# A winner search on the upper 16 bits of each word, in three gathered stages, with the open columns settled on whole words

## The chip, the cores and the metric

The kernel runs on the 8 cores of one Trainium2 chip, without any exchange between them. The time is the device time in microseconds of the slowest core. Each core has five engines: TensorE (PE), VectorE (DVE), ScalarE (ACT), GpSimd (POOL) and SyncE (SP), and 16 DMA engines that all queues share.

## The reference

A graph attention layer over 8192 nodes with 128 features and 4 heads:

```python
h = max(layernorm(x), 0)
proj = einsum('nf,hfo->hno', h, W)
scores = leaky_relu(s_src[:, :, None] + s_tgt[:, None, :])
attn = softmax(adj[None, :, :] + scores, axis=1)
vals = einsum('hij,hjo->hio', attn, proj) + h
out = x + elu(vals).mean(axis=0)
```

adj is 8192 x 8192 in fp32 (268 MB). About one entry in a thousand and the whole diagonal are drawn from 0.05 to 1e9; the rest is 0. The scores are small beside that. So the softmax over a column is, except for entries very close together, a one at the column's largest entry and zeros elsewhere. A core has 1024 rows of adj. For each of the 8192 columns it has to know whether the column's maximum lies in its own rows, and in which of them; then row j of h is added to the sum of that own row. If a doubt is left in any column (two entries within a gap of 528), a flag is set and the core runs a general path that computes the softmax in full.

## The kernel before

Each core gets adj turned (a column is a contiguous row in HBM) and cut into pieces by rows of adj: `own` (its 1024), `first`, `second0`, `second1` (1024 each), `third` and `fourth` (2048 each), all fp32. Column j lies in partition j // 64, tile j % 64.

- Own stage (VectorE, with loads that SP issues): 32 chunks of 1 MB, ring of 5; a `tensor_reduce` (L619, `own_max`) gives the maximum of each column in 8 blocks of 128. After each group of 16 tiles `mark_own` marks the columns whose own maximum is not below the diagonal's entry.
- Packing: marked columns are put into a list without gaps. TensorE counts ranks (L477, L478), `place` (VectorE, L711 to L722) makes the one-hot places and the carried numbers, TensorE moves them (L482), `decode` (VectorE, L740 to L760) turns them into indices and bounds. A list has 128 columns a tile.
- Narrow stage: GpSimd issues an indirect DMA (L374, a gather) for each tile of a list: 128 rows of 1024 words. ScalarE compares them with each column's own maximum in one pass, a sigmoid with a sum (L545). `first` has 8 tiles a list and 4 lists, `second0` and `second1` 6 tiles and 4 lists each. The columns that `second0` beats are left out of `second1` (L401, L404 on GpSimd).
- Deep stage: two lists of 8 tiles against `third`, two lists of 6 against `fourth`, 2048 words a column. Odd tiles go to VectorE (a reduce, L819), even ones to ScalarE. Beside `third`, the block of 128 own rows that has the maximum is gathered, and `near_best` (L849) finds the row in it. The rows of x of the last lists are gathered and normalized by VectorE (L766 to L790).
- Sum: a one-hot over the own rows (L867) times h, by `win` (L883), goes to TensorE (L492).
- Tail: projection by W (L502), elu, mean over the heads, output.

The order on each engine is the order in which its block is written. Rings tie them: SP loads chunk n when chunk n - 5 is reduced; a gather waits until its buffer is compared. The numbers are in `build_program`: sizes of lists, ring depths, `NARROW` (the order of the narrow lists) and `DEEP_BY_VECTOR`.

## Time and profile before

| | before |
|---|---|
| time, median of 3 runs | 350.75 us (350.6 to 350.94) |
| span of the profiled execution (core 7, the slowest) | 350.3 us |
| spans of the 8 cores | 336.4 to 350.3 us |
| VectorE, ScalarE, GpSimd, TensorE busy | 226.1, 161.1, 171.1, 53.8 us |
| moved by DMA | 99.40 MB, mean 284 GB/s |
| granted TensorE clock, mean of core 7 | 0.991 |

Busy time is the time in which an engine has an instruction in work. A gather counts as busy while GpSimd makes its descriptors, not while the bytes move. In the rows, a line number is that of the kernel before; `arena` is the one tensor in SBUF in which all buffers lie; `[x <-Y]` says how long the engine was idle before the row and what ended it.

### The profile page before, as it was taken

To read this page: it belongs to the slowest core of one execution; us is meant where nothing else is said; L and a number is where in the kernel's file an instruction comes from. 1 tells how busy PE (TensorE), PEld (TensorE's weight loads), DVE (VectorE), ACT (ScalarE), POOL (GpSimd) and SP (SyncE) were. 2 spreads that over 40 slices of the span, in tenths; PEclk is the share of its full clock that TensorE was granted. 3 is DMA by queue.
4 is the path that set the end of the run, shared out by engine and by line. 5 is a ranking of instruction groups with operands and counts; after the bars stand their busy time and mean duration, and the time that the engine had idled before them with its cause. 6 is when DMAs were issued, how large, how long until landed. Compare 5 with 4: busy or idle time off the path is not lost.

```text
span 350.3 us, 1654 instructions; the slowest of 8 cores (336.4 to 350.3 us)
## 1 busy us (share of the span) xinstructions
PE 53.8 (15%) x247; PEld 25.6 (7%) x247; DVE 226.1 (65%) x541; ACT 161.1 (46%) x223; POOL 171.1 (49%) x202
## 2 busy tenths in 40 slices
PE   2100010010000010001000000010000000869990
PEld 1000000000000010001000000010000000324340
DVE  4965999690199998497003750166333999999774
ACT  5920002122408412377889869932332403576161
POOL 9910027007115038477576777777770472670052
PEclk9999999999999999999999999999999999998998
DMA  7999999999999999999999998899999669877001
GB/s 225 318 326 318 350 312 282 317 330 330 326 324 332 319 334 331 330 320 340 319 317 297 309 305 255 246 275 324 321 308 347 208 166 385 286 261 285 2 17 52
DMA packets 23878, 99.40 MB, mean 284 GB/s; under 512 B 4769, under 2 KB 7330, under 8 KB 16492
## 3 DMA queue, kind: packets, MB, share of 16 engines
q0 software_dynamic: 16448, 64.31, 57.0%
q1 hardware_dynamic: 5696, 34.08, 28.7%
q10 hardware_dynamic: 1716, 0.82, 1.0%
q14 instruction: 14, 0.11, 0.1%
q8 instruction: 4, 0.07, 0.1%
HBM read 107.52 MB, written 0.52 MB: 308 GB/s over the span
## 4 chain that ended last, share of the span: by engine, by line
DMA 34%; DVE 32%; POOL 12%; issue 11%; PE 6%; another core or an unknown queue 2%; ACT 2%; DVEq 0%; POOLq 0%
DMA arena<-first,arena 15%; DVE arena L619 12%; POOL arena L374 12%; DMA arena<-own 9%; PE bank L492 5%; DMA arena<-third,arena 4%; DMA arena<-second,arena 4%; DVE arena L719 3%; DVE arena L867 2%; DVE arena L819 2%; DMA arena<-diag 2%; DVE arena L722 1%; DVE arena L1019 1%; ACT arena L545 1%
## 5 line engine op out<-in xcount | busy, mean ns | idle before, releaser
L545 ACT ACTIVATE arena<-arena 128x1024 f32<-128x1024 f32 (+2 forms) x97 | 122.4, 1263 | 105.4 <-DMA arena<-first,arena 29.7
L619 DVE TENSOR_REDUCE arena<-arena 128x16 f32<-128x2048 f32 x32 | 77.1, 2835 | 16.1 <-DMA arena<-own 16.1
L374 POOL DMA_INDIRECT arena<-first,arena x32 | 33.3, 1040 | 75.6 <-DVE arena L750 68.0
L374 POOL DMA_INDIRECT arena<-second,arena x48 | 51.3, 1069 | 32.1 <-DVE arena L750 17.4
L477 PE MATMUL bank<-arena 128*128 128x9 bf16 (+2 forms) x12 | 2.3, 193 | 217.4 <-DVE arena L630 123.0
L819 DVE TENSOR_REDUCE arena<-arena 128x1 f32<-128x2048 f32 (+1 forms) x14 | 29.5, 2106 | 7.8 <-DMA arena<-third,arena 6.0
L678 DVE SCALAR_TENSOR_TENSOR arena<-arena 128x8 f32<-128x8 f32 (+1 forms) x10 | 1.7, 165 | 38.1 <-ACT arena L545 37.9
L492 PE MATMUL bank<-arena 128*128 128x512 f32 x48 | 22.9, 634 | 3.2 <-DVE arena L883 2.0
L545 ACT ACT_TABLE_LOAD x4 | 5.1, 1283 | 39.6 <-DMA arena<-first,arena 39.5
L374 POOL DMA_INDIRECT arena<-x,arena x12 | 12.7, 1062 | 16.4 <-DVE arena L750 13.4
L719 DVE TENSOR_TENSOR arena<-arena 128x1024 bf16<-128x1024 uint32 (+2 forms) x12 | 19.9, 1662 | 0.0
L374 POOL DMA_INDIRECT arena<-third,arena x16 | 16.2, 1015 | 4.3 <-issue 4.3
L374 POOL DMA_INDIRECT arena<-own,arena x16 | 16.0, 1002 | 4.3 <-issue 4.3
L545 ACT ACTIVATION_READ_ACCUMULATOR arena<-arena 128x1 f32 x97 | 18.1, 186 | 0.0
L374 POOL DMA_INDIRECT arena<-fourth,arena x12 | 12.1, 1009 | 11.9 <-DVE arena L750 8.4
L477 PEld LDWEIGHTS bank<-arena 128*128 128x128 bf16 x12 | 1.3, 105 | 220.4 <-DVE arena L630 125.4
L904 DVE CAST arena<-arena 128x64 bf16<-128x64 f32 x1 | 13.9, 13944 | 5.2 <-POOL arena L364 5.2
L482 PE MATMUL bank<-arena 128*128 128x56 bf16 (+1 forms) x136 | 8.0, 220 | 56.4 <-DVE arena L722 50.5
L693 DVE TENSOR_TENSOR arena<-arena 128x6 f32<-128x6 f32 x4 | 0.7, 164 | 22.4 <-ACT arena L545 22.4
L467 POOL TENSOR_TENSOR arena<-arena 128x256 f32<-128x256 f32 x6 | 4.4, 728 | 21.6 <-DVE arena L1019 21.6
L579 ACT ACTIVATE arena<-arena 128x2048 f32<-128x2048 f32 x8 | 14.5, 1896 | 0.0
L905 DVE CAST arena<-arena 128x64 bf16<-128x64 f32 x1 | 14.0, 13962 | 0.0
(135 smaller groups left out, 204.2 us busy)
## 6 DMA issues: line engine op xcount, KB each, us to landing
arena<-own SPq DMA_DIRECT2D x32, 1024.0 KB, 13.6
arena<-second,arena POOLq DMA_INDIRECT x48
arena<-x ACTq DMA_DIRECT2D x1, 512.0 KB, 26.2
arena<-first,arena POOLq DMA_INDIRECT x32
out<-arena SPq DMA_DIRECT2D x4, 128.0 KB, 2.3
arena<-W ACTq DMA_DIRECT2D x1, 256.0 KB, 20.7
arena<-third,arena POOLq DMA_INDIRECT x16
arena<-own,arena POOLq DMA_INDIRECT x16, 18.7
```

Of the source, the lines that this page charges most:

```text
L374: pool.indirect_dma_start(to, None, rows, bass.IndirectOffsetOnAxis(index, 0), bounds_check=last, oob_is_err=False).then_inc(landed, 16)
L467: pool.tensor_tensor(two_sb[b], m_sb[b][:, 0:2, :], m_sb[b][:, 2:4, :], ALU.add).then_inc(e_two, 1)
L482: mm = pe.matmul(slots_ps[:, 0:slots * C], at_lo[:, t, :], carried_of(tiles, slots)[:, t].rearrange("p k c -> p (k c)"), start=(t == 0), s ...
L492: mm = pe.matmul(agg_ps[u][:, :], h_listed[:, n, :], hot[n][:, u * 512:(u + 1) * 512], start=(n == 0), stop=(n == NL - 1))
L545: return act.activation(rows, rows, ACT.Sigmoid, bias=start, scale=STEEP, accum_out=reached)
L579: act.activation(ring_d[b], zero.to_broadcast([P, DEEP]), ACT.Copy).then_inc(c_ring_d, 1)
L619: dve.tensor_reduce(own_sub[:, n * CHUNK:(n + 1) * CHUNK, :], ring_a[n % RA].rearrange("p t (s i) -> p t s i", s=SUB), AX.X, ALU.max).then ...
L719: step(dve.tensor_tensor(at_lo[:, 0:tiles, :], lo_i[:, 0:tiles].unsqueeze(2).to_broadcast([P, tiles, P]), iota_lo.unsqueeze(1).to_broadcas ...
L819: dve.tensor_reduce(top_d[:, n:n + 1], ring_d[n % RD][:, 0:vector_columns(n)], AX.X, ALU.max).then_inc(d_top, 1)
L867: dve.tensor_scalar(hot[n], iota_own, winner[:, n:n + 1], None, ALU.is_equal).then_inc(l_hot, 1)
L904: step(dve.tensor_copy(pay_own[:, :, 0], part_at.to_broadcast([P, NT])))
L905: step(dve.tensor_copy(pay_own[:, :, 1], iota_t))
```

## The change

The host also cuts each fp32 word of adj in two and hands over the upper 16 bits as bf16 tensors: `own_upper`, `first_upper` (2048 rows of adj), `second_upper` (2048), `third_upper` (3072). The whole words stay in `own`, `rest0` (4096) and `rest1` (3072). The search runs on the upper halves, and what they can't tell is marked as open.

```diff
-    FT, ST = 8, 6
+    FT, ST = 8, 5
-    TT, LT = 8, 6
+    TT = 7
+    ND = NP * TT
+    NL = ND + 1
-    BATCHES = [(0, 3), (3, 6), (6, 7), (7, 9), (9, 10), (10, 11), (11, 12)]
+    BATCHES = [(0, 4), (4, 7), (7, 10), (10, 12), (12, 14)]
-    CHUNK = 2
+    CHUNK = 4
-    RA, RN, RD = 5, 14, 8
+    RA, RN, RD = 4, 16, 6
+    DEEP_BY_VECTOR = {3, 6, 9, 11, 13}
```

The own stage folds 4 tiles a chunk with two-input maxima in place of a reduce; the host has put the 8 blocks so that halves can be folded onto each other:

```diff
-                def own_max(g, k):
-                    dve.tensor_reduce(own_sub[:, n * CHUNK:(n + 1) * CHUNK, :],
-                                      ring_a[n % RA].rearrange("p t (s i) -> p t s i", s=SUB), AX.X, ALU.max).then_inc(a_top, 1)
+                def own_halves(g, k):
+                    dve.tensor_tensor(half_1, rows[:, :, 0:w], rows[:, :, w:2 * w], ALU.max).then_inc(a_top, 1)
+                    dve.wait_ge(a_top, n + 1)
+                    step(dve.tensor_tensor(half_2, half_1[:, :, 0:w // 2], half_1[:, :, w // 2:w], ALU.max))
+                    after_steps()
+                    step(dve.tensor_tensor(half_3[:, k * CHUNK:(k + 1) * CHUNK, :], half_2[:, :, 0:w // 4],
+                                           half_2[:, :, w // 4:w // 2], ALU.max))
```

ScalarE's compare takes its scale from memory (a power of two made in `decode` from the exponent of the own maximum), so that one step of bf16 is 16 in the sigmoid's argument. A sum of 0.3 or more means beaten, a small one means open. Some tiles go to VectorE, folded and reduced:

```diff
+                            act.activation(ring_n[k % RN], ring_n[k % RN], ACT.Sigmoid, bias=start[:, n:n + 1],
+                                           scale=scale[:, n:n + 1].bitcast(F32), accum_out=reached[:, n:n + 1]).then_inc(n_sum, 1)
+                def deep_max(n):
+                    rows, w = ring_d[n % RD], THIRD // 2
+                    dve.wait_ge(d_in[n % RD], 16 * (n // RD + 1))
+                    step(dve.tensor_tensor(rows[:, 0:w], rows[:, 0:w], rows[:, w:2 * w], ALU.max))
...
+                    step(dve.tensor_reduce(top_d[:, n:n + 1], rows[:, 0:w // 4], AX.X, ALU.max))
```

GpSimd gathers for each of the 14 deep tiles the row of `third_upper`, the block and x together. It takes the square roots too (a power of -0.5), and ScalarE normalizes with a relu. The columns that are still open after the third stage go into one more list of 128, which is decided on whole words:

```diff
+                gather_second(3)
+                pool.wait_ge(c_ring_d, RD)
+                gather_deep(0)
+                gather_deep(1)
+                roots(2)
+                pool.wait_ge(idx_rs, 1)
+                gather(own_r, own, idx_r, r_in[0])
+                gather(rest_r[1], rest1, idx_r, r_in[2])
+                gather(rest_r[0], rest0, idx_r, r_in[1])
+                gather(h_listed[:, ND, :], x, idx_r, x_in[ND])
+                roots(3)
...
+                deep_max(13)
+                judge_deep(4)
+                mark_tied()
+                hot_batch(4)
+                place("tied", 0)
+                decode_tied()
+                own_of_tied()
+                dve.wait_ge(x_in[ND], 16)
+                variances(3, h_listed[:, ND:NL, :], 1)
+                scales(3)
+                judge_tied()
```

On VectorE, the second group of the own stage begins so before (L619 is a chunk of 2 tiles, L711 to L722 the placing of the first group's list):

```order
L619 TENSOR_REDUCE arena<-arena 128x16
L711 SCALAR_TENSOR_TENSOR arena<-arena,bank 128x16
L712 TENSOR_SCALAR arena<-bank 128x1
L714 TENSOR_SCALAR arena<-arena 128x16
L715 TENSOR_SCALAR arena<-arena 128x16
L717 TENSOR_TENSOR arena<-arena 128x128
L719 TENSOR_TENSOR arena<-arena 128x2048
L722 TENSOR_TENSOR arena<-arena 128x896
```

and now so (L647 to L651 are a chunk of 4 tiles, the number behind a row is its results a partition):

```order
L647 TENSOR_TENSOR arena<-arena 128x2048
L649 TENSOR_TENSOR arena<-arena 128x1024
L651 TENSOR_TENSOR arena<-arena 128x512
L724 SCALAR_TENSOR_TENSOR arena<-arena,bank 128x16
L725 TENSOR_SCALAR arena<-bank 128x1
L727 TENSOR_SCALAR arena<-arena 128x16
L728 TENSOR_SCALAR arena<-arena 128x16
L730 TENSOR_TENSOR arena<-arena 128x128
L732 TENSOR_TENSOR arena<-arena 128x2048
L735 TENSOR_TENSOR arena<-arena 128x640
```

The placing keeps its place; each chunk is three two-input operations in place of one reduce, and there are 4 chunks a group for 8.

On GpSimd, the end of the deep stage was this (`fourth` is the last piece of adj, x the rows that are normalized):

```order
L374 DMA arena<-x,arena 128x128 x6
L374 DMA arena<-fourth,arena 128x2048 x7
L374 DMA arena<-x,arena 128x128 x3
L374 DMA arena<-fourth,arena 128x2048
L374 DMA arena<-x,arena 128x128 x3
L374 DMA arena<-fourth,arena 128x2048 x4
L467 TENSOR_TENSOR arena<-arena 128x256
```

and is now this (the last tile of the deep stage, roots, and the four gathers of the open list):

```order
L414 DMA arena<-third_upper,arena 128x3072
L414 DMA arena<-own,arena 128x128
L414 DMA arena<-x,arena 128x128
L451 TENSOR_TENSOR arena<-arena 128x7
L414 DMA arena<-own,arena 128x1024
L414 DMA arena<-rest,arena 128x3072
L414 DMA arena<-rest,arena 128x4096
L414 DMA arena<-x,arena 128x128
L451 TENSOR_TENSOR arena<-arena 128x1
L481 TENSOR_TENSOR arena<-arena 128x256
```

The x rows moved ahead to their tile, and the last four gathers stand behind everything and before the tail's additions (L481).

## Rows read from the trace of the kernel before

**Rows 1.** The profile page: busy us by engine, and the DMA line.
```profile
PE 53.8 (15%) x247; PEld 25.6 (7%) x247; DVE 226.1 (65%) x541; ACT 161.1 (46%) x223; POOL 171.1 (49%) x202
DMA packets 23878, 99.40 MB, mean 284 GB/s; under 512 B 4769, under 2 KB 7330, under 8 KB 16492
```
**Rows 2.** Windows: stretch, length, busy PE PEld DVE ACT POOL, clock, DMA share, GB/s.
```profile
50.34:161.00 110.66, 4.82 (x74) 3.71 (x74) 81.74 (x159) 40.51 (x64) 45.34 (x46) 1.00 0.99 323
161.00:229.60 68.60, 2.32 (x34) 1.69 (x34) 20.00 (x88) 59.89 (x102) 49.25 (x57) 1.00 0.93 295
229.60:332.60 103.00, 32.76 (x96) 14.46 (x96) 75.61 (x231) 37.53 (x40) 50.97 (x50) 0.98 0.79 264
332.60:350.30 17.70, 8.97 (x21) 3.76 (x21) 10.97 (x24) 7.39 (x10) 7.23 (x12) 0.91 0.12 34
```
**Rows 3.** Timeline (start us, us, engine, line, operation): first list's gather and compares.
```profile
59.38 0.99 POOL L374 DMA_INDIRECT arena<-first,arena  x1 [0.27 <-issue]
...
60.12 1.15 ACT L545 ACTIVATE arena<-arena 128x1024 f32<-128x1024 f32 x1
...
93.84 1.15 ACT L545 ACTIVATE arena<-arena 128x1024 f32<-128x1024 f32 x1 [1.75 <-DMA arena<-first,arena]
```
**Rows 4.** Groups by form, VectorE: shapes, count, busy us, mean ns, idle before.
```profile
L819 DVE TENSOR_REDUCE arena<-arena 128x1 f32<-128x2048 f32 x11 | 25.1, 2278 | 7.8 <-DMA arena<-third,arena 6.0 <-issue 1.8
...
L719 DVE TENSOR_TENSOR arena<-arena 128x2048 bf16<-128x2048 uint32 x4 | 9.1, 2285 | 0.0
L867 DVE TENSOR_SCALAR arena<-arena 128x1024 f32<-128x1024 f32 x12 | 8.2, 753 | 0.0
L719 DVE TENSOR_TENSOR arena<-arena 128x1024 bf16<-128x1024 uint32 x6 | 7.3, 1218 | 0.0
```
**Rows 5.** Timeline of ScalarE: compares of 2048 columns back to back.
```profile
305.49 1.99 ACT L545 ACTIVATE arena<-arena 128x2048 f32<-128x2048 f32 x1
...
307.47 1.99 ACT L545 ACTIVATE arena<-arena 128x2048 f32<-128x2048 f32 x1
```
**Rows 6.** Timeline of GpSimd and VectorE, start to 20 us.
```profile
5.12 12.55 POOL L367 MEMSET arena<- 128x1024 f32 x14
17.63 1.37 POOL L368 MEMSET arena<- 128x1536 f32 x1
...
5.20 13.94 DVE L904 CAST arena<-arena 128x64 bf16<-128x64 f32 x1 [5.20 <-POOL arena L364]
```
**Rows 7.** Timeline: two gathers that began inside a two-input operation of VectorE.
```profile
155.66 2.29 DVE L719 TENSOR_TENSOR arena<-arena 128x2048 bf16<-128x2048 uint32 x1
...
156.50 2.32 POOL L374 DMA_INDIRECT arena<-second,arena  x1 [0.70 <-issue]
...
198.80 1.75 DVE L719 TENSOR_TENSOR arena<-arena 128x1536 bf16<-128x1536 uint32 x1
...
198.86 2.55 POOL L374 DMA_INDIRECT arena<-second,arena  x1 [0.27 <-issue]
```
**Rows 8.** Timeline of VectorE: scan of a second list, and its block indices.
```profile
197.46 0.19 DVE L630 TENSOR_TENSOR_SCAN arena<-arena 128x12 bf16<-128x12 bf16 x1
...
203.26 0.17 DVE L758 TENSOR_SCALAR arena<-arena 128x8 uint32<-128x8 f32 x1
```
**Rows 9.** Timeline of VectorE: statistics of 8 tiles, and two block searches.
```profile
103.51 1.64 DVE L766 BATCH_NORM_STATS2 arena<-arena 128x6 f32<-128x128 f32 x8
...
240.02 0.34 DVE L849 SCALAR_TENSOR_TENSOR arena<-arena 128x128 f32<-128x128 f32 x1
...
240.29 0.35 DVE L849 SCALAR_TENSOR_TENSOR arena<-arena 128x128 f32<-128x128 f32 x1
```
**Rows 10.** DMA issues by line: count, KB each, median us to landing.
```profile
arena<-x,arena POOLq DMA_INDIRECT x12, 3.8
```
**Rows 11.** Timeline of VectorE: the last weighted tile, and the copy behind TensorE.
```profile
329.66 0.29 DVE L883 TENSOR_SCALAR arena<-arena 128x128 f32<-128x128 f32 x1
...
332.63 0.69 DVE L1008 COPY arena<-bank 128x512 f32<-128x512 f32 x1 [1.70 <-PE bank L492]
```

More of the change, by code:

```diff
@@ L408, in gather_x @@
[L408 to L421 removed]
+                    gather_narrow("second", g)
@@ L765, in variances @@
+                def variances(s, tiles, n):
                     for i in range(n):
-                        ins = dve.bn_stats(stats[:, i, :], tiles[:, i, :])
+                        ins = dve.bn_stats(stats[s][:, i, :], tiles[:, i, :])
                     step(ins)
                     after_steps()
-                    me, qe, mo, qo = (stats[:, 0:n, i] for i in (1, 2, 4, 5))
-                    step(dve.tensor_tensor(mean[:, 0:n], me, mo, ALU.add))
-                    step(dve.tensor_tensor(half[:, 0:n], me, mo, ALU.subtract))
```

828 lines of the change are left out of this document (420 added, 408 removed).

## The prediction, made before the changed kernel ran

> **What bounds the kernel now.** I read the busy line and the DMA line first [rows 1]: VectorE is busy 226 of 350 us, ScalarE 161, GpSimd 171, and 99.4 MB move at a mean of 284 GB/s. No engine is full, so I cut the span into stages [rows 2]. From the first gather (50.34) to 161 the DMA engines are busy 99% of the time at 323 GB/s: the stage that streams the core's own 33.5 MB, with the narrow gathers beside it, is bound by bytes. From 161 to 229.6 (the rest of the narrow gathers) they are at 93%. From 229.6 to 332.6 (the deep gathers) they are at 79%, and VectorE, with 75.6 of 103 us, and GpSimd's issue take turns. The last 17.7 us (projection, elu, store) touch nothing of adj. The first gathered list shows what a full DMA queue does: the last of its eight gathers is issued at 59.38, but their tiles are compared from 60.12 to 93.84, one each 4.8 us [rows 3].
>
> **Does the path stay the fast one?** I counted the lists on the reference's inputs with the new rules (for core 7, whose span is the longest): at most 932 columns in a list of 1024 places, 579 in 640, 830 in 896, and 76 tied in 128. The other cores lie below or within ten of that. So the flag stays 0. The same count gives the bytes: own 16.8 MB, first 15.1, second 9.4, third 10.1, blocks and x 1.7, tied 2.4, in all some 56 MB with the small loads, for 99.4 before. At 323 GB/s that is 175 us; bytes alone no longer set the end, and I must follow the engines.
>
> **Durations.** A row of a two-input VectorE op takes 1218 ns for 1024 results and 2285 for 2048, so 151 ns plus 1.04 ns a result; a reduce of 2048 takes the same 2278 [rows 4]. The new folds are two-input ops on 16-bit words. No row has such an op of any length, so I bound it: at one result a step, 2.29, 1.22 and 0.68 us for the three folds of a chunk; at two a step 1.22, 0.68 and 0.42. The one-input 1024-wide f32 op with a mean of 753 ns shows that two results a step exist. The op of 2285 ns reads 8 bytes for each result and a fold reads 4, so at equal bytes a fold makes two; I take the fast end: 2.38 us a chunk with two waits of 0.03, where the slow end is 4.25. The Trainium skill (VectorE: DVE Perf Modes, The perf-mode tier table) says that `tensor_tensor` runs at 2x on bf16 in SBUF and 1x on fp32; the fp32 and uint32 rows agree, no row here has the bf16 case; by it the sum stays as it is.
>
> A ScalarE compare of 2048 columns is 1.98 us from start to start [rows 5], so one of 3072 is 2.84. The words are now 16 bits and the scale comes from memory; neither has a row; I take nothing for them, and bound them by 0 and +0.2 us (the length of the accumulator read behind each). The Trainium skill (ScalarE: Activation LUTs, What ACT_TABLE_LOAD costs) puts each [128,1] pointer operand at about 93 ns; no run here shows it; by it 48 compares add an estimated 4.5 us. A gather holds GpSimd 0.99 + 0.27 = 1.265 us.
>
> **A, start to first gather (50.3 before).** GpSimd clears its rings in 12.55 + 1.37 us, and the two CASTs at VectorE's head end only with it at 19.1 [rows 6]; what waits on a semaphore behind them waits too. Now it clears 16 x 1024, 1792 and 1920 words, 17.6 for 13.9 us, with 0.4 less ahead: 22.6. Behind it: the rest of chunk 0 (1.1), three chunks (7.1), mark to the scan 2.8, its rest 1.3, a chunk 2.4, the placing 3.8 (the 2285 ns op and 0.8 for 640 carried words), a chunk 2.4, decode to the list 0.8, and 0.9 to the gather: 45.3. Only four chunks are in flight, so the DMA stands still from some 17 to 22.6.
>
> **B, narrow stage (50.3 to 229.6 before).** There are 32 + 20 gathers for 80, each of 2048 16-bit words, the same 4 KB. ScalarE is now the chain: 42 compares of 1.98 us, then 3 + 3, and VectorE takes four. First tile compared at 50 (landing 3.8 us as for the x rows [rows 10], table 1.3). VectorE's folds of the second and third group ask for a chunk about each 4.7 us (220 GB/s) while the list wants 3.8 MB, which is over 323 GB/s together: I let the first list end at 71 (2.4 us a tile + last compare). Then second first-list 88, S0 98, a wait for the third list's gather (issued at 94) to 98.5, 114.5, S1 124.5, fourth 140.5. VectorE's own work (a group: four chunks 9.5, place 3.8, decode 1.7, mark 4.0, and 4.5 of the first list's) fits beside it: own list 3 at 114. From the fourth list: mark, rank, place, slots, decode 4.6, gather at 145.3; five gathers, landing 155.5, the vector fold of 2048 2.1, judging 0.9: the scan at 158.5. It was 229.58. What was hidden and now is late next: ScalarE's 1.98 us a tile, and the row of one list's decode behind the other's compare.
>
> **C, deep stage (229.6 to 332.6 before).** Scan to list was 5.8 us [rows 8], now 5.6: 164.1. But GpSimd issues 42 gathers (tile, block, x for each of 14) from 151.6: 53.1 us, and 1.0 waiting at the tenth for VectorE's fold of the fourth: the last block is issued at 204.5 and lands at 207.5. Everything of the second seven is behind it on VectorE, in order: blocks 4.1 (reduce 896, seven of 0.27 [rows 9], six small), fold of 3072 2.7, seven bn_stats of 0.2 (1.64 for eight) and their ops 2.2, judging 0.75 + three one-hots 2.0, fold 2.7 + 0.75 + 1.35, fold 2.7 + 0.75 + scan 0.4: 228. One-hots 1.35, placing 3.2, slots 1.0, decode 0.7: the tied list at 234.2. The removed pieces are 28 deep tiles for 14, the normalizing of x on VectorE (now on ScalarE, beside), and the fourth gather.
>
> **D, the tied list, all new.** Four gathers for 76 columns of 32 KB. No row has so few long rows; 2.4 MB at 284 GB/s is 8.5 us if all engines share it, 17 if half do; I take 12 to the landing of 4096 words and x at 14.5. Then variance 1.2, root and scale 0.6, the 4096-word reduce 4.4 (twice 2.19), five pairs of small ops 1.1, one-hot 0.75: 22.6, at 256.8. Bounds 18 to 28. The last matmuls take 2.7 us from the end of the op that releases them to the copy [rows 11]: 259.5.
>
> **E, the tail** stays 17.7 [rows 2]: 277.2. Held gathers and small ops of VectorE beside a gather lengthen things (two that did so stand in [rows 7]; of 108 gathers of adj some five did): +4. The span comes to 281, and with the 0.4 between the profiled span of 350.3 and the median of 350.75, **281.5 us**. Gain by stage: A 5, B 66, C 27, D -25, held -4.
>
> **Rivals.** (1) Folds at one result a step. Each chunk +1.87, a group with its mark +8.0; the first list comes at +10.7, own list 3 so late that VectorE sets the pace: +22.5 at the fourth list, +1.6 for the narrow folds, +4.2 for three deep ones: 310. For it: no 16-bit row. Against: the byte argument.
>
> (2) The gathers land as slowly as before while the own stream runs. At 4.8 us a tile [rows 3] the first list ends at 89 for 71, and the second loses about 5 more until the last chunk is in: +23, 304. For it: the 34 us from the last issue to the last landing. Against: the own stream was then always full, and will ask for 220 GB/s in bursts.
>
> (3) Slower: GpSimd's gathers are held by two-input ops. During VectorE's ops at 155.66 and 198.80 gathers took 2.32 and 2.55 us for 0.99 [rows 7]. VectorE's own stage is now made of such ops. If each of 94 gathers took 2.82 with its gap, GpSimd would set everything: 45.3 + 265 + the 72 us from the last deep gather to the end = 382. It passes 350 at 2.48 us a gather. Against it: only a gather that starts inside such an op is held, to the op's end, and from 115 on VectorE has few. The Trainium skill (SBUF — State Buffer, Who interferes with whom) has a VectorE op with two SBUF inputs contend with a GpSimd op that reads SBUF, and infers that descriptor generation needs only the write side; the 2.32 us row differs, and the measurement decides. By the page's inference the 4 us of E would fall away, 277.5.
>
> (4) A list overflows after all, the flag is set and the general path runs over all of adj four times: milliseconds. The count speaks against it.
>
> **Numbers.** Forecast 0.68, its own range 268 to 294; (1) 0.13; (2) 0.14; (3) 0.03; (4) 0.01; 0.01 for no change by rest. Another 0.01 or so is a form of it faster than 262. 262 to 312 takes in (1) and (2) but for their upper tails. Below 0.2% (0.7 us) no difference can be told. Faster 0.95, same 0.01, slower 0.04.
>
> **What would show it.** Folds at 1.22, 0.68 and 0.42 us; GpSimd's memsets and the CASTs' end at 22.6; first gather near 45; the first list's compares 2.0 to 2.6 apart and the later ones 2.0 with ScalarE near full from 70 to 140; the second pair's scan near 158; then ScalarE with long gaps and GpSimd without; tied list from 234 to 257; 17.7 behind the last matmul. Wrong would be: folds of 2.3 us, compares waiting for landings beyond 90, gathers over 1.5 us in the mean, or a tied stage over 28 us.

## The result, and the profile after

The changed kernel took 311.88 us (median of five executions, 310.64 to 314.82), the kernel before 350.75 us beside it; the ratio is 0.8901, with a 95% interval of 0.8842 to 0.8961. Two later measurements of the same changed kernel, on chips 11 and 14, gave 312.08 and 311.15 us. The forecast was 281.5 us, with its own range of 268 to 294. So it is faster, as said, but 30 us slower than forecast: the median lies 18 us past the forecast's own range and 0.1 us inside the 312 that takes in the rivals, and the profiled execution, 314.82 us with a span of 313.0, lies past that too. All figures are of fast executions, but for the median of e6 below, which holds a slow one of 304.31 us.

The page of the changed kernel, slowest core again core 7. In the lines PEclk (the granted TensorE clock in tenths) and DMA (busy share in tenths) each digit is one of 40 slices of 7.8 us:

```profile
PE 62.8 (20%) x251; PEld 28.2 (9%) x251; DVE 193.5 (62%) x533; ACT 158.3 (51%) x157; POOL 141.8 (45%) x168
...
PEclk9999999999999999999999999755598559775697
DMA  6948979999989399998039876703381000250002
...
DMA packets 15990, 57.26 MB, mean 183 GB/s; under 512 B 3057, under 2 KB 5617, under 8 KB 13772
...
L576 ACT ACTIVATE arena<-arena 128x2048 bf16<-128x2048 bf16 x48 | 99.9, 2082 | 6.8 <-DMA arena<-first_upper,arena 6.0
...
L503 PE MATMUL bank<-arena 128*128 128x512 f32 x60 | 33.7, 723 | 59.4 <-ACT arena L590 42.6
```

Against [rows 1], bytes fall from 99.4 to 57.3 MB (some 56 were counted). No engine's busy sum falls by the 38.9 us of the time; VectorE's, 226.1 to 193.5, comes nearest. The same stages as [rows 2], cut at the first gather, the scan of the second pair's list, the tied gather and the release of the last copy:

```profile
50.02:175.56 125.54, 5.96 (x106) 4.41 (x106) 79.33 (x257) 106.57 (x106) 67.77 (x61) 1.00 0.81 256
175.56:268.97 93.41, 33.55 (x88) 14.77 (x89) 49.11 (x174) 31.23 (x32) 40.62 (x37) 0.76 0.37 109
268.97:295.47 26.50, 9.62 (x16) 3.44 (x14) 10.02 (x26) 3.44 (x4) 4.63 (x5) 0.64 0.27 96
295.47:313.00 17.53, 8.98 (x21) 3.75 (x21) 10.96 (x24) 7.39 (x10) 7.24 (x12) 0.88 0.13 36
```

In the first, ScalarE (the fourth engine column) is busy 106.6 of 125.5 us: it is the chain there. In the second nobody is: 93.4 us with no engine over 53% and the DMA at 37% is a row of waits. The last two stages came out near the forecast's 25.3 (counted from the list, not the gather) and 17.7.

Milestones of core 7, forecast and measured, in us:

| | forecast | measured | late by |
|---|---|---|---|
| CASTs and memsets end | 22.6 | 22.4 | 0 |
| first list / first gather | 44.4 / 45.3 | 44.5 / 50.0 | 0 / 4.7 |
| first compare | 50 | 60.8 | 10.8 |
| first list compared | 71 | 82.6 | 11.6 |
| fourth list compared | 140.5 | 154.8 | 14.3 |
| its gather | 145.3 | 159.4 | 14.1 |
| scan of the second pair | 158.5 | 175.6 | 17.1 |
| tied list ready | 234.2 | 268.5 | 34.3 |
| last copy released | 259.5 | 295.5 | 36.0 |
| end | 277.2 (281 with the allowance of 4) | 313.0 | 35.8 |

Two losses carry it: 11.6 us up to the end of the first list, and 17.2 us between the second scan and the tied list. The rest is 5.5 us between the two and 1.7 us in the tied stage. The timeline of the start:

```profile
4.76 14.34 POOL L406 MEMSET arena<- 128x1024 f32 x16
4.84 17.55 DVE L938 CAST arena<-arena 128x64 bf16<-128x64 f32 x1 [4.84 <-POOL arena L403]
...
41.62 1.22 DVE L647 TENSOR_TENSOR arena<-arena 128x2048 bf16<-128x2048 bf16 x1
42.88 0.69 DVE L649 TENSOR_TENSOR arena<-arena 128x1024 bf16<-128x1024 bf16 x1
43.61 0.43 DVE L651 TENSOR_TENSOR arena<-arena 128x512 bf16<-128x512 bf16 x1
...
44.53 0.17 DVE L762 TENSOR_SCALAR arena<-arena 128x8 uint32<-128x8 f32 x1
...
50.02 1.24 POOL L414 DMA_INDIRECT arena<-first_upper,arena  x1 [27.75 <-issue]
...
60.80 2.10 ACT L576 ACTIVATE arena<-arena 128x2048 bf16<-128x2048 bf16 x1
...
82.83 0.17 DVE L689 SCALAR_TENSOR_TENSOR arena<-arena 128x8 bf16<-128x8 f32 x1 [18.89 <-ACT arena L576]
```

The folds are at two results a step to within 0.01 us, and the list stands where it was put. But the gather starts 5.5 us behind it (1.1 in the kernel before), and its first tile is compared 10.8 us behind the gather. What VectorE then waits for, 18.9 us, is ScalarE. The windows from there to the end of the first list, and to the middle of the second:

```profile
50.00:82.60 32.60, 0.94 (x18) 0.73 (x18) 13.30 (x34) 18.31 (x17) 18.26 (x16) 1.00 0.97 309
50.00:104.00 54.00, 2.49 (x46) 1.89 (x46) 33.52 (x86) 39.71 (x38) 23.55 (x21) 1.00 0.90 291
```

The DMA engines are busy 97% of the first of them.

And the second loss, with the last rows of the tied stage:

```profile
175.56 0.18 DVE L657 TENSOR_TENSOR_SCAN arena<-arena 128x10 bf16<-128x10 bf16 x1
...
195.92 1.09 DVE L866 TENSOR_REDUCE arena<-arena 128x7 f32<-128x896 f32 x1 [8.13 <-issue]
...
203.06 0.35 DVE L870 SCALAR_TENSOR_TENSOR arena<-arena 128x128 f32<-128x128 f32 x1 [1.65 <-issue]
205.64 0.08 DVE L870 DVE_READ_ACCUMULATOR arena<-arena 128x1 f32 x1 [2.23 <-issue]
...
213.02 0.27 DVE L805 TENSOR_SCALAR arena<-arena 128x1 f32<-128x1 f32 x1
214.08 1.00 POOL L414 DMA_INDIRECT arena<-third_upper,arena  x1 [12.98 <-DVE arena L805]
218.12 1.92 POOL L451 TENSOR_TENSOR arena<-arena 128x7 f32<-128x7 f32 x1
...
264.65 0.17 DVE L724 SCALAR_TENSOR_TENSOR arena<-arena,bank 128x14 uint32<-128x14 f32 x1 [3.17 <-PE bank L492]
...
268.97 1.07 POOL L414 DMA_INDIRECT arena<-own,arena  x1 [19.42 <-DVE arena L779]
...
278.61 2.86 ACT L613 ACTIVATE arena<-arena 128x3072 f32<-128x3072 f32 x1 [24.84 <-DMA arena<-rest,arena]
...
295.47 0.59 ACT L617 COPY arena<-bank 128x512 f32<-128x512 f32 x1 [9.29 <-PE bank L503]
```

GpSimd stands still for 13 us in the middle of its 42 gathers, where the forecast had 1.0. It waits for the fold of the fourth deep tile (L805), because only six deep buffers exist. That fold stands on VectorE behind `listed_blocks(0)`, whose rows from L866 to L879 take 14.5 us: between its small instructions VectorE stands idle for up to 2.2 us at a time, released by nothing of this program that the trace shows (it says "issue", or "remote", which is another core or an unknown queue). I call these stops pauses. On core 0 the first and the last row of the same blocks stand 3.7 us apart:

```profile
195.32 1.09 DVE L866 TENSOR_REDUCE arena<-arena 128x7 f32<-128x896 f32 x1 [12.62 <-DMA arena<-own,arena]
...
198.99 0.17 DVE L879 TENSOR_TENSOR arena<-arena 128x7 f32<-128x7 f32 x1
```

Cores 1 to 4 have 3.7 us too, core 5 has 11.8 and core 6 9.1. The second seven blocks take 3.7 us on all (the forecast had 4.1 for each). The same kind of stops stands on core 7 of the kernel before between 253 and 269 us, and none on its core 0.

### The profile page after: what moved, and what is told of

Its sections match the earlier page's. It is cut to its first block, busy times and chain, and to the rows that moved or that the text cites. A ratio compares the mean times of both kernels' runs of the same rounds, so it can differ in the third digit from the quotient of the medians.

```text
span 313.0 us, 1519 instructions; the slowest of 8 cores (300.0 to 313.0 us)
## 1 busy us (share of the span) xinstructions
PE 62.8 (20%) x251; PEld 28.2 (9%) x251; DVE 193.5 (62%) x533; ACT 158.3 (51%) x157; POOL 141.8 (45%) x168
## 4 chain that ended last, share of the span: by engine, by line
DVE 30%; ACT 20%; issue 18%; DMA 14%; POOL 8%; PE 5%; another core or an unknown queue 2%; DVEq 0%; POOLq 0%
ACT arena L576 18%; DMA arena<-first_upper,arena 9%; POOL arena L414 6%; DVE arena L938 6%; PE bank L503 5%; DMA arena<-x,arena 3%; DMA arena<-second_upper,arena 2%; DVE arena L647 2%; ACT arena L590 2%; DVE arena L732 2%; DVE arena L900 1%; DVE arena L870 1%; DVE arena L920 1%; DVE arena L649 1%
## 5 line engine op out<-in xcount | busy, mean ns | idle before, releaser
L576 ACT ACTIVATE arena<-arena 128x2048 bf16<-128x2048 bf16 x48 | 99.9, 2082 | 6.8 <-DMA arena<-first_upper,arena 6.0
L414 POOL DMA_INDIRECT arena<-first_upper,arena x32 | 36.0, 1124 | 46.1 <-issue 35.0
L503 PE MATMUL bank<-arena 128*128 128x512 f32 x60 | 33.7, 723 | 59.4 <-ACT arena L590 42.6
L414 POOL DMA_INDIRECT arena<-second_upper,arena x20 | 22.7, 1137 | 37.3 <-ACT arena L576 18.0
L584 ACT ACTIVATE arena<-arena 128x3072 bf16<-128x3072 bf16 x9 | 26.5, 2946 | 23.0 <-DMA arena<-third_upper,arena 15.5
L414 POOL DMA_INDIRECT arena<-third_upper,arena x14 | 15.3, 1096 | 16.4 <-DVE arena L805 13.0
L503 PEld LDWEIGHTS bank<-arena 128*128 128x128 f32 x60 | 13.6, 235 | 78.1 <-issue 60.4
L938 DVE CAST arena<-arena 128x64 bf16<-128x64 f32 x1 | 17.5, 17545 | 4.8 <-POOL arena L403 4.8
L647 DVE TENSOR_TENSOR arena<-arena 128x2048 bf16<-128x2048 bf16 x16 | 19.5, 1221 | 0.0
L732 DVE TENSOR_TENSOR arena<-arena 128x2048 bf16<-128x2048 uint32 (+3 forms) x11 | 19.1, 1733 | 0.0
L939 DVE CAST arena<-arena 128x64 bf16<-128x64 f32 x1 | 17.5, 17526 | 0.0
L451 POOL TENSOR_TENSOR arena<-arena 128x7 f32<-128x7 f32 (+2 forms) x4 | 5.7, 1426 | 22.6 <-DVE arena L822 22.6
L941 DVE TENSOR_SCALAR arena<-arena 128x64 f32<-128x64 f32 x1 | 15.6, 15573 | 0.0
L866 DVE TENSOR_REDUCE arena<-arena 128x7 f32<-128x896 f32 x2 | 2.2, 1090 | 21.0 <-issue 21.0
```

The source lines that it names most:

```text
L414: pool.indirect_dma_start(to, None, rows, bass.IndirectOffsetOnAxis(index, 0), bounds_check=last, oob_is_err=False).then_inc(landed, 16)
L451: pool.tensor_tensor(rstd[k], var[k], power[k], ALU.pow).then_inc(n_std, 1)
L503: mm = pe.matmul(agg_ps[u][:, :], h_listed[:, n, :], hot[n][:, u * 512:(u + 1) * 512], start=(n == 0), stop=(n == NL - 1))
L576: act.activation(ring_n[k % RN], ring_n[k % RN], ACT.Sigmoid, bias=start[:, n:n + 1], scale=scale[:, n:n + 1].bitcast(F32), accum_out=reac ...
L584: act.activation(ring_d[n % RD], ring_d[n % RD], ACT.Sigmoid, bias=from_d[:, n:n + 1], scale=scale_d[:, n:n + 1].bitcast(F32), accum_out=r ...
L647: dve.tensor_tensor(half_1, rows[:, :, 0:w], rows[:, :, w:2 * w], ALU.max).then_inc(a_top, 1)
```

## The experiments

Each is one edit to the changed kernel, but e9, e12 and e14, which join several. Beside the median stands a second measure: the mean span of cores 0 and 2, on which the first blocks took 3.7 us in every trace. The third column has it for the profiled execution, which the rows below are from. A single execution is not steady enough to compare by: over the thirteen of the unchanged kernel this mean runs from 302 to 305.6 us. The last column is therefore the mean over all executions. For the unchanged kernel it agrees within 1 us, so a difference of 2 us shows in it, and one of 1 us does not. The kernel before, measured beside the experiments on four chips, has 342.9 to 344.3 us there, so the chips can be compared.

| run | edit | median us | cores 0, 2, profiled | cores 0, 2, all |
|---|---|---|---|---|
| the changed kernel, three times | none | 311.88, 312.08, 311.15 | 303.6, 304.1, 303.6 | 303.6, 304.1, 303.3 |
| e1_deep_first | deep fold ahead of the blocks | 311.31 | 304.9 | 303.6 |
| e2_reduce | two chunks reduced, not folded | 315.23 | 306.7 | 306.8 |
| e4_hold_own | own chunks held back | 314.22 | 307.0 | 307.6 |
| e5_pack_first | tied list packed earlier | 309.19 | 302.0 | 301.8 |
| e6_act_clears | ScalarE clears the narrow buffers | 301.96 | 290.8 | 292.3 |
| e7_warm | an extra gather at the start | 309.96 | 295.1 | 302.2 |
| e8_vector_takes | five compares to VectorE | 304.88 | 301.5 | 301.0 |
| e9_all | e1, e5, e6, e8 together | 291.42 | 285.8 | 284.7 |
| e10_pad | six one-word memsets more | 311.09 | 303.7 | 303.5 |
| e11_bound_first | memsets wait for VectorE's first three | 303.12 | 294.9 | 296.6 |
| e12_x_last | late x gathers, on top of e1 | 300.85 | 291.5 | 291.4 |
| e14_best | all that paid | 288.43 | 278.5 | 276.9 |

### Why the first gather leaves 5 us late

Two chunks of the second group reduced instead of folded:

```diff
+                    if g == 1 and k >= 2:
+                        eighth = OWN // FOLDS
+                        dve.tensor_reduce(half_3[:, k * CHUNK:(k + 1) * CHUNK, :],
+                                          rows.rearrange("p t (f i) -> p t i f", i=eighth), AX.X, ALU.max).then_inc(a_top, 1)
...
```

> Chunks 2 and 3 of the second group are folded by one reduction each (some 4.3 us by 0.96 GHz of rows like the 128x1024 one at 1.22) instead of three two-input instructions (2.35 us). The first list stands at 44.6 and its first gather starts at 50.02, 5.4 us later, just as VectorE's row of six two-input folds ends (49.74 to 50.21). Theory (the gather is held while VectorE issues two-input instructions back to back): the first gather starts at 45 to 47 and the first compare of ScalarE at 56 to 58 instead of 60.8; the kernel takes 308 to 312 us, as two chunks cost 2 us more each. Rival (the first gather needs some 5 us to start whatever VectorE does): it starts at 50 again and the kernel takes 311 to 315 us.

The gather started at 48.94 us, in the middle of the reduces, by the timeline of core 7 (list, the two reduces, gather):

```profile
44.53 0.17 DVE L768 TENSOR_SCALAR arena<-arena 128x8 uint32<-128x8 f32 x1
...
45.43 14.10 DVE L649 TENSOR_REDUCE arena<-arena 128x512 bf16<-128x4096 bf16 x2
48.94 1.22 POOL L414 DMA_INDIRECT arena<-first_upper,arena  x1 [26.66 <-issue]
```

So the folds don't hold it, and the rival was right, also in its time. (A reduce cost 7.05 us, not the 4.3 that I had set; the kernel became slower by 3.) ScalarE's first compare nevertheless came at 55.12, 6.2 us behind the gather where it had been 10.8. During the two long reduces fewer own buffers came free, so fewer own chunks were asked for; the eighth compare still ended only at 82.1. That fits the sharing of the DMA engines that e4 tests below.

An extra gather ahead of the memsets:

```diff
+                pool.memset(idx_w, 0).then_inc(w_idx, 1)
+                pool.wait_ge(w_idx, 1)
+                pool.indirect_dma_start(warm_rows, None, x, bass.IndirectOffsetOnAxis(idx_w, 0), ...)
...
+                pool.wait_ge(w_in, 16)         # ahead of the first real gather
```

> One more gather, of 128 rows of x into a buffer that nobody reads, stands on GpSimd ahead of the memsets. Theory F (nothing gathers before about 49 us): the memsets behind it start late or its rows land at 49, the first real gather starts at 49 to 50, 311 to 316 us. Rival L (the first gather of a program is slow to start, by some 5 us): the extra one pays it beside the memsets, the real first one starts at 45 to 46 and its rows land 4 us sooner; 306 to 310 us. If neither (the real one still at 50 although the extra one landed by 20), the 5 us belong to what VectorE does then.

The first real gather now started 1.0 us behind its list, which speaks for a cold start; and the first gather of e6 (below) and of e8, which had none ahead, did so too, which speaks against it. What those programs have in common is only that the instructions ahead of the gather in GpSimd's program are not the same as in the changed kernel: some more, or sixteen fewer. So I added instructions that do nothing:

```diff
+                for i in range(PADS):
+                    pool.memset(idle_words[:, i:i + 1], 0.0)
```

> Six memsets of one word each stand on GpSimd ahead of those of the tied bounds, and nothing else is changed. In all four kernels whose GpSimd program has other instructions ahead of the first gather (a gather more, six memsets more, sixteen less) it starts 1.0 to 1.1 us behind its list; in the changed kernel and the four with the same GpSimd program there it starts 4.4 to 6 us behind. Theory (GpSimd's own instructions are late there, by where the gather falls in its program): with six more, the gather starts at 45.5 to 46 and the time falls by 1 to 4 us against the same kernel without them. Rival (it is VectorE's work or the list after all): 48.8 to 50.9 again, no change within 1 us.

The timeline of core 7, the list and the first two gathers:

```profile
44.73 0.17 DVE L766 TENSOR_SCALAR arena<-arena 128x8 uint32<-128x8 f32 x1
45.84 2.10 POOL L418 DMA_INDIRECT arena<-first_upper,arena  x1 [23.37 <-DVE arena L766]
48.21 1.83 POOL L418 DMA_INDIRECT arena<-first_upper,arena  x1 [0.27 <-issue]
```

It left at 45.84 to 45.87 on all eight cores: theory right for the start. For the time it was wrong: 303.7 us on cores 0 and 2, as without, and 1.0 us less in the median than the changed kernel on the same chip. The first compare came at 57.3 instead of 60.8 on core 7, but the eight were through at 82.0 instead of 82.6. This window of e10, gather to eighth compare, says why (columns as in [rows 2]):

```profile
50.00:82.00 32.00, 0.93 (x18) 0.73 (x18) 13.44 (x34) 18.49 (x18) 13.91 (x15) 1.00 1.00 307
```

The DMA engines are busy all of it. An earlier request changes who is served, not when all is in. Why GpSimd's own instruction comes late is not shown; that it depends on what lies ahead of it in the program is. It is no fixed time either: e11 (below), which puts only one wait ahead, has its lists at 34.6 to 36.7 and its first gathers 4.9 to 6.1 us behind them.

### What the first list waits for

```diff
+                    if n == HELD_FROM:          # own chunk 10
+                        for b in range(FT):
+                            sp.wait_ge(n_in[b], 16)
```

> SyncE issues the own chunks from number 10 on only when the eight tiles of the first list have landed. Theory (the first list's tiles land late because they share the DMA engines with the own chunks: 10.55 MB move in 50 to 84 at 310 GB/s, 3.7 MB of it own chunks): ScalarE's gaps between its first eight compares (4.6 us) go, they end at 76 to 78 instead of 82.64, VectorE's wait of 18.9 us behind them shrinks by as much, the own stage ends late but under cover, and the kernel takes 305 to 308 us. Rival (the tiles land late because of their own descriptors): the first compare is at 60 to 61 again, the eight end at 82, and the held chunks cost 0 to 4 us, 312 to 316 us.

ScalarE's timeline of it, the last compare of the first list and the third of the second:

```profile
69.76 2.08 ACT L580 ACTIVATE arena<-arena 128x2048 bf16<-128x2048 bf16 x1
...
76.92 2.10 ACT L580 ACTIVATE arena<-arena 128x2048 bf16<-128x2048 bf16 x1 [0.84 <-DMA arena<-first_upper,arena]
```

And its window of the same 54 us as above:

```profile
50.00:104.00 54.00, 2.48 (x46) 1.88 (x46) 35.24 (x98) 35.86 (x34) 27.04 (x25) 1.00 0.95 293
```

The first list was through at 71.84, 10.8 us sooner and with no gap in it: the own chunks had held it. But the second list's tiles now came in beside the held chunks: ScalarE waited 0.8 to 3.3 us ahead of six of its next compares, and by 104 it had worked 35.9 us instead of 39.7. The kernel lost 3 us. Over 50 to 104 the two moved 293 and 291 GB/s: holding some back changed the order, and not how long own chunks and two lists take together. My theory was right on the cause and wrong on the price; the time was in the rival's range, whose mechanism (the first compare again at 60) did not come.

So bytes have to move earlier. From 16 to 24 us the DMA row of the page stands at 4: the four own buffers are full and VectorE stands at its casts. Either ScalarE, idle till 59.5, clears the narrow buffers:

```diff
-                for b in range(RN):
-                    pool.memset(ring_n[b].bitcast(F32), 0.0)
...
+                for b in range(RN):
+                    act.activation(ring_n[b].bitcast(F32), zero.to_broadcast([P, WIDE // 2]), ACT.Copy).then_inc(c_ring_n, 1)
...
+                pool.wait_ge(c_ring_n, RN)     # GpSimd, ahead of the first gather
```

> ScalarE clears the sixteen narrow buffers (16 activations of 128x1024, some 0.95 us each by its 128x1536 ones at 1.39, so till about 29 us), not GpSimd; GpSimd's memsets then end at about 8 instead of 22.3, and VectorE's casts, held beside them for 17.5 us, end there too. The first list stands 8 to 12 us sooner, at 33 to 37 instead of 44.6. In all kernels so far, with lists ready at 49.2 to 49.8 (before) or 44.5 (changed), the first gather starts at 48.8 to 50.9. Theory F (something fixed in time lets no gather start before about 49): it starts at 49 to 50 again and the kernel takes 308 to 314 us. Rival L (5 us of latency behind the list, a cold queue): it starts at 38 to 42, the first compare comes 8 to 10 us sooner, and the kernel takes 300 to 306 us.

List at 35.6 on core 7, first gather at 36.7, first compare at 51.2, eighth through at 73.9, and 13 us less on cores 0 and 2 (11 over all executions). Both of my theories on the gather were off (1.1 us behind its list, neither fixed in time nor 5 late), the time was inside the rival's range.

e7 had shown a cheaper way. Its timeline of VectorE, core 0, the bounds and the first fold:

```profile
5.06 0.19 DVE L948 TENSOR_SCALAR arena<-arena 128x64 f32<-128x64 f32 x1
7.05 1.23 DVE L654 TENSOR_TENSOR arena<-arena 128x2048 bf16<-128x2048 bf16 x1 [1.80 <-DMA arena<-own_upper]
```

The same two on core 7:

```profile
6.77 17.85 DVE L948 TENSOR_SCALAR arena<-arena 128x64 f32<-128x64 f32 x1 [1.56 <-DMA arena<-diag]
8.56 16.05 DVE L654 TENSOR_TENSOR arena<-arena 128x2048 bf16<-128x2048 bf16 x1
```

On both, GpSimd's sixteen memsets run from 7.04. On core 0 the bounds (L948) are through before and the two-input fold runs beside them in its usual 1.23 us. On core 7 the diagonal lands 1.7 us later, the one-input op meets the memsets, lasts 17.85 us, and the fold stands behind it. The spans differ by 13.5 us (287.9 and 301.4). This was luck of one execution: cores 0, 3 and 6 had it so, and in the other three executions of e7 cores 0 and 2 stand at 303.9 to 305.4, as without the extra gather. So the memsets are made to wait:

```diff
+                after_steps()
+                dve.sem_inc(c_bound, 1)        # VectorE, behind the bounds
...
+                pool.wait_ge(c_bound, 1)       # GpSimd, ahead of the memsets
```

> GpSimd starts its memsets of the rings only once VectorE's first three small instructions (two casts and the bounds) are through; with the diagonal landing at 5 to 9 us these memsets end 1 to 5 us later than now. With the extra gather, on cores 0, 3 and 6, where the three were through before the memsets began, the two-input folds ran from 7.05 us beside the memsets at their usual 1.23 us, the first list stood at 35.1 to 35.4 and the spans were 287.9 to 291.1; on the others the bounds stood for 17.85 us, the first fold behind it for 16.05, the list came at 45.65, and the spans were 301.4 to 305.4. Theory (only the three small one-input instructions are held by the memsets, and they hold the folds behind them): the list at 35 to 37 on all cores, first compare 9 to 12 us sooner, kernel at 296 to 301 us. Rival (the folds are held by the memsets too, once these run): list at 40 to 46, 306 to 313 us.

List at 34.6 to 36.7 on the eight cores, 303.12 us, 9 us less on cores 0 and 2 (7 over all executions): theory right, though 2 us over its range. The Trainium skill (SBUF — State Buffer, Who interferes with whom) has a one-input op in a two-port mode contend with GpSimd, and a two-input op only with a GpSimd op that reads SBUF; a memset reads nothing, and 17.85 against 1.23 us agree.

### ScalarE's 48 compares

```diff
+    for g, i in ((0, 3), (0, 5), (3, 5), (3, 6), (3, 7)):
+        NARROW_BY_VECTOR.add(STARTS["first", g] + i)
...
```

> Two tiles of the first list's eight (the fourth and sixth) and three of the fourth list's (the last three) are folded by VectorE instead of compared by ScalarE, 2.1 to 3 us each there. ScalarE is busy without a gap from 74 to 171 us in the changed kernel while VectorE idles 18.9 us behind the first list and 5 to 15 us behind the fourth. Theory (ScalarE's 48 compares at 2.08 us set the time to the second scan, 175.6): five compares less, of which the three of the last list are on the path in full and the two of the first in part: second scan at 166 to 170, the kernel at 302 to 306 us. Rival (it goes over to the landing of the tiles or to VectorE's own queue): under 3 us of gain, 309 to 313 us.

The second scan came at 171.1 and 171.8 on cores 2 and 0 for 173.8 and 175.4: some 3 us for five compares of 2.08, not 6 to 10. Two of them lie in the list that waits for bytes; that these gained nothing is my reading, no run has the other three alone. Cores 0 and 2 gained 2.3 us (2.7 over all executions). The median fell by 7, into the theory's range, but by luck: this and e6, e7, e9 ran on a chip with its pauses elsewhere, so I read the medians of the four with care.

### The deep stage

```diff
-                listed_blocks(0)
                 deep_max(3)
+                listed_blocks(0)
```

> deep_max(3) stands ahead of listed_blocks(0) on VectorE. In the trace of the changed kernel GpSimd stands still for 12.98 us (201.1 to 214.08, released by L805 of deep_max(3)) on the slowest core, 8.7 and 9.1 us on cores 6 and 5, and 0 to 1.2 us on cores 0 to 4. Theory (the ring of six deep buffers, held by a fold that stands behind a wait for blocks): that idle time goes to under 2 us on every core, the tied list of the slowest core comes at 256 to 259 instead of 268.97, and the kernel takes 300 to 305 us against 311.9. Rival (VectorE's own stalls decide, 10 us of pauses inside listed_blocks(0) on cores 5 to 7): the pauses remain, the ring wait is gone, and the second listed_blocks still starts at 235 or later, so the time is 309 to 313 us.

Two rows of the timeline of core 7, one of VectorE and one of GpSimd:

```profile
205.22 0.08 DVE L870 DVE_READ_ACCUMULATOR arena<-arena 128x1 f32 x1 [1.08 <-issue]
...
214.28 1.52 POOL L451 TENSOR_TENSOR arena<-arena 128x7 f32<-128x7 f32 x1 [8.32 <-DVE arena L822]
```

The ring wait is gone, as said, and the next one stands in its place: GpSimd's roots wait 8.3 us for the variances (L822), which lie behind the same blocks with their pauses. The tied gather came at 263.9 for 269.0; cores 0 and 2, which had waited 1.2 us at most, gained nothing, and the median, 311.31, is the same within its interval. The rival holds: the pauses decide on the disturbed cores.

```diff
-                for b in range(len(BATCHES) - 1):
+                for b in range(len(BATCHES) - 2):
                     sum_batch(b)
                 pack("tied", 0)
+                sum_batch(len(BATCHES) - 2)
```

> TensorE ranks and packs the tied list ahead of the sums of the last two batches but one, not behind all four. In the trace of the changed kernel VectorE waits 3.17 us for the ranks of the tied list, behind 20 matmuls that can only start at 253.91. Theory: the wait goes to under 1 us, the tied gather leaves 3 us earlier, the sums that are moved are hidden behind the tied gathers, and the kernel takes 308 to 310 us. Rival (the sums come late in turn and hold the last copy): no gain, 311 to 313 us.

309.19 us, as the theory said, though cores 0 and 2 gained not 3 but 1.8 us (302.0, and 301.8 over all executions). The wait for the ranks is gone, by VectorE's timeline on core 7:

```profile
255.65 1.52 DVE L901 TENSOR_SCALAR arena<-arena 128x1024 f32<-128x1024 f32 x2
257.08 0.17 DVE L725 SCALAR_TENSOR_TENSOR arena<-arena,bank 128x14 uint32<-128x14 f32 x1
```

The x gathers of the second seven tiles behind all others, their statistics and sums behind the tied list (on top of e1; `pack("tied", 0)` moves ahead of those sums):

```diff
-                        gather(h_listed[:, n, :], x, idx_d[:, n:n + 1], x_in[n])
+                        if l == 0:
+                            gather(h_listed[:, n, :], x, idx_d[:, n:n + 1], x_in[n])
...
                 gather_deep(1)
-                roots(2)
+                for n in range(TT, ND):
+                    gather(h_listed[:, n, :], x, idx_d[:, n:n + 1], x_in[n])
```

> The gathers of x for the second half of the deep tiles stand behind all row and block gathers (seven gathers of 1.27 us = 8.9 us off the way to the last block), their statistics, roots and weighted sums behind the tied list; the deep fold stands ahead of the blocks as in the first of these experiments. Theory (GpSimd's 42 gathers in a row, 54 us, set the way from the second list to the tied list): last deep gather at 211 to 214 instead of 219 to 223 on undisturbed cores, the tied gather at 243 to 248 instead of 255 to 258, the end 8 to 11 us sooner, 299 to 304 us. Rival (the sums of the second half then come too late: 20 matmuls of 0.72 us behind the normalized rows and the roots of GpSimd, for which the tied stage's 26 us are too short): the tied gather comes sooner but the end does not, 308 to 313 us.

300.85 us. On cores 0 and 2 the tied gather came at 246.7 and 243.6 for 257.3 and 257.8 in e1, the end 13.4 us sooner. That is more than the seven gathers' 8.9, as VectorE's statistics of the seven tiles (2.4 us on core 0) and the rank wait go with them; how the gain divides was not tried. The tied stage pays a little back: TensorE's 28 matmuls start only at 264.6 on core 7, and the stage takes 29.3 us for 26.5.

### All together, and where the pauses belong

> Four edits together: ScalarE clears the narrow buffers, VectorE takes five compares of the first stage, the deep fold stands ahead of the blocks, the tied list is packed ahead of the last sums. Theory (they stand in a row and add): 3 us of the pack order, 0 to 8 of the deep fold, 6 to 9 of the five compares, 0 (F) or 8 (L) of the clearing: 290 to 300 us. Rival (the DMA engines bind from 50 to 105 us, where 310 GB/s flow): the gains ahead of 105 us fall away, 300 to 306 us.

291.42 us, inside the theory's range: early and late gains stand in a row. Over all executions cores 0 and 2 gained 19 us, where e6, e8 and e5 alone gained 11.4, 2.7 and 1.9, and e1 nothing.

> All that paid: ScalarE clears the narrow buffers, GpSimd's remaining memsets wait for the bounds, VectorE takes five compares of the first stage, the deep fold stands ahead of the blocks, the tied list is packed ahead of the sums of the second half, whose x gathers, statistics and roots come last. The fourth kernel with four of these edits took 291.4 us; the x gathers gave some 8 us more on top of fold and packing (300.85 against 311.3 and 309.2 apart). Theory (the way through GpSimd's 42 gathers is in full on the path): 281 to 287 us, with the list at 35, the second scan at 158 to 163 and the tied gather at 228 to 236. Rival (TensorE's sums of the second half, 28 matmuls of some 0.5 us behind the last x rows, or the DMA engines take over): 288 to 292 us.

288.43 us, ratio 0.8206 (0.8151 to 0.8261) to the kernel before, beside 311.15 for the changed kernel on the same chip. That is 1.4 us over the theory's range on the median; cores 0 and 2 are at 278.5. Its stages on core 7, by the windows:

```profile
36.76:162.13 125.37, 5.96 (x106) 4.40 (x106) 94.40 (x286) 95.87 (x96) 67.23 (x60) 1.00 0.86 265
162.13:240.09 77.96, 20.97 (x66) 9.46 (x66) 46.52 (x160) 29.18 (x25) 38.80 (x37) 0.72 0.47 133
240.09:270.00 29.91, 18.07 (x36) 7.75 (x36) 12.42 (x40) 6.13 (x10) 6.04 (x6) 0.71 0.24 85
270.00:287.90 17.90, 9.31 (x22) 3.75 (x21) 10.96 (x24) 7.39 (x10) 7.24 (x12) 0.91 0.12 34
```

The first is 13 us earlier and no shorter than before; it still ends with the fourth list's compares. The second is 15 us shorter, the third 3.4 us longer (in e12 it was 2.8).

> The changed kernel once more, beside the one above. Of the three chips that the experiments ran on, two showed pauses of VectorE on cores 4, 5 and 7 between 178 and 215 us that no wait of the program explains (2 to 27 us in a core), in every kernel but none on cores 0 to 3; on the third (the kernels with ScalarE's clears, the extra gather, the five folds and the four edits) no core had one. Theory C (they belong to the chip and the die, not to the kernel): if this chip shows them here, it shows them in the kernel above too, and the other way round. Rival K (they belong to where an instruction lies in the program): here yes, as in all three runs of this program, and in the kernel above, which shares most of its edits with the four that had none, not. 309 to 315 us with them, 304 to 308 us without.

One statement in it is wrong: I had looked at cores 4 to 7 alone. On the chip of e6 to e9 the first blocks took 7.6 to 15.0 us on cores 1 and 3 (but 3.7 on core 1 of e6), and 3.7 on cores 4 to 7. On the other chips it was the other half: core 7 in all eleven traces of the new program and its variants, 7.2 to 14.6 us, core 5 in nine, cores 0 to 3 never. The sizes of 2 to 27 us were also too large, as I had counted waits for blocks that show no releaser. Here it took 10.0 us on core 7 of the changed kernel, and 10.7 on core 7 of e14 beside it (timeline, first and last row of it):

```profile
183.05 1.09 DVE L893 TENSOR_REDUCE arena<-arena 128x7 f32<-128x896 f32 x1 [7.47 <-DMA arena<-own,arena]
...
193.72 0.17 DVE L906 TENSOR_TENSOR arena<-arena 128x7 f32<-128x7 f32 x1
```

Rival K expected none here for e14; so the pauses go with the chip and the half of it, in every program tried. What makes them was not tried. Cores 0 and 2 give an estimate of their price: the slowest core of the changed kernel lies 5.6 to 9.4 us above them in its three traces. The slowest core without pauses in these traces took 304.3 to 306.1 us, so without them the kernel would take an estimated 306 us, still 24 above the forecast.

## Why the prediction was wrong, step by step

- **Folds**: right. 1.22, 0.69 and 0.43 us; rival 1 did not come. No list overflowed (rival 4), and gathers cost 1.03 to 1.14 us in the mean, not the 2.8 of rival 3. Its mechanism is there, though. I take the traces of the changed kernel, its second measurement and e10, all cores, from 45 to 175 us. The gathers that began inside a two-input operation of VectorE of over 0.6 us took 1.41 us in the mean (191 of them, 16-bit folds) and 1.77 us (127, `uint32`). The 1109 others took 1.00 us, those that began inside a reduce too, and only one of them was over 1.3 us.
- **A**: the list at 44.4 was right to 0.1 us, with the casts held till the memsets end (at 22.4; the sum's own terms give 22.4 too, not 22.6). The step from the list's last row to the gather, 0.9 us as in the kernel before, was 5.3 (5.5 from its start). e10 prices this miss at 1 us or nothing.
- **B, the first list's end at 71**: the step that failed first. I had seen that own chunks and list together ask for more than 323 GB/s, and still took 3.8 us for the first landing and 2.4 us a tile. Measured: 10.8 us from gather to compare and 2.8 us a tile, with the DMA at 97% to 100%. e4 shows that it is the shared bytes: with the own chunks held, 6.2 us and no gap. Rival 2 had the mechanism, and at 4.8 us a tile an end at 89 for the 82.6 measured. Late by 11.6.
- **B, the compares**: 2.08 us for 1.98. The bound of 0 to +0.2 held, and I had taken 0 of it. The Trainium skill (ScalarE: Activation LUTs, What ACT_TABLE_LOAD costs) gives 93 ns to each pointer operand, and 1.99 us [rows 5] against a mean of 2082 ns over 48 agrees. From the first list's end to the fourth's stand 34 compares, so +3.4, and waits of 1.4 for the 2.2 that I had put in: +2.7. From the fourth list's gather to the scan it was +3: the last tile landed 11.4 us behind the gather for 10.2, and two folds of 2.1 us stood behind it where the sum has one.
- **C**: the second step that failed, by 17.2 us. On core 0, without pauses, scan to tied gather took 82.8 us, where the forecast's 75.7 to the list and 0.4 for the gather make 76.1. The 6.7 us between them are in the main a root of 1.9 us on GpSimd's way that I had costed at nothing, a block that landed 4.1 us behind its gather for 3.0, and a wait for the ranks of 4.2 that the sum does not have (e5: 1.8 of gain). The rest, 10.6 us on core 7, is the 10.8 that its first blocks took longer than on core 0, through the ring's wait that I had put at 1.0 us or through the roots' (e1). Stops of the same kind stood in the trace before; I had read none of them.
- **D and E**: nearly right, 27.0 from the list for 25.3, and 17.5 for 17.7. Of the 1.7 us, 1.0 is the way from the last one-hot to the copy, 3.7 for 2.7: the last four matmuls, behind 16.8 us without one and at a granted clock of 0.64 in the mean of that stage, took 3.62 us, where the mean of one was 0.634 before. The held gathers, +4, have no place of their own in the measured time: single gathers are stretched (2.4 and 1.7 us at 58 and 61) where bytes bind anyway.
- **The range** of the forecast, 268 to 294 with a chance of 0.68, was missed by 18 us, and the outer 312 stopped at rival 1 and 2 taken one at a time. The late first list and the late deep stage came together, and I had treated rivals as alternatives where they could add. That the median lies just inside 312 is luck: neither rival has the pauses or the wait for the ranks.

## What to carry to other kernels

Where a stage's bytes are near what the DMA engines move, a consumer's start is read from the bytes that must be in by then, not from a latency; asking earlier or holding others back only changes who is late. A stretch before such a stage in which the DMA engines are half idle is worth looking at first: here three instructions on 64 words a partition, caught beside a row of memsets, cost 7 to 9 us. And before a chain on one core is summed up, compare the cores: one that waits for nothing shown, where its neighbours don't, is another term of the sum.

## What the runs showed of the hardware

- A one-input op of 64 words on VectorE lasted 17.85 us beside GpSimd's memsets; a two-input fold on 16-bit words ran beside them unhindered (1.23 us), and one behind the held op lasted 16.05.
- Six one-word memsets more on GpSimd moved the first gather from 4.3 to 6.4 us behind its list (all cores of nine traces) to 1.1 us, on all cores.
- A gather of 128 rows held GpSimd for 1.0 us, and for 1.4 us (16-bit) or 1.8 us (`uint32`) in the mean when it began inside a two-input operation of VectorE; a reduce did not lengthen it.
- A stretch of small VectorE ops that takes 3.7 us took up to 15 on one to four cores, always of one half of the chip, in all fifteen traces of the new program and its variants; single stops in it were up to 9.3 us long.
- `pow` of 128x7 on GpSimd took 1.5 to 1.9 us, longer than a gather's issue.
- The granted clock of TensorE was 1.00 up to the second scan, though TensorE did next to nothing, and 0.76 and 0.64 in the two stages behind it, where it had worked 33.6 of 93 us; a 128x512 matmul took 723 ns in the mean.
